# The merged stage: mixing ten groups behind instead of twelve, and two strips between the last group's steps

**Trace summary.** How to read it: one execution, slowest core, us unless ns; L and a number is a source line. 1 busy time by engine, 2 the same in 40 slices (tenths; PEclk the granted TensorE clock), 3 DMA queues, 4 the chain that set the end, 5 groups by cost and what they waited for, 6 DMA issues and landing times. The chain is left out here.

```text
span 11188.2 us, 143599 instructions
## 1 busy us (share of the span) xinstructions
PE 9206.5 (82%) x47174; PEld 3900.1 (35%) x47174; DVE 9461.2 (85%) x10783; ACT 7809.1 (70%) x5262; POOL 4962.5 (44%) x1540
## 2 busy tenths in 40 slices
PE   0499996888869999999999999996688876666666
PEld 0133332444424444444444444442344432222222
DVE  9777777999957888888888888885799988888888
ACT  0477776999847777777777777773699975555555
POOL 0377774444412222222222222220344449999998
PEclk9999998999989999999999999997899997777777
DMA  9566665666624666666666666666566668777776
GB/s 376 217 229 230 230 230 188 242 243 239 231 63 116 209 207 209 209 209 209 208 209 209 209 209 210 209 210 231 217 241 244 239 229 286 273 272 274 275 273 229
DMA packets 776600, 2528.62 MB, mean 226 GB/s; under 512 B 62064, under 2 KB 464880, under 8 KB 596208
## 3 DMA queue, kind: packets, MB, share of 16 engines
q1 hardware_dynamic: 776560, 2528.15, 65.9%
HBM read 1579.99 MB, written 947.91 MB: 226 GB/s over the span
## 5 line engine op out<-in xcount | busy, mean ns | idle before, releaser
L1336 PE MATMUL ft_psb<-ft_col_m,ft_zh 128*128 128x512 f16 x8192 | 2436.5, 379 | 0.0
L748 POOL TENSOR_TENSOR l_up_lo<-l_exact,l_up_hi 128x2304 f16<-128x2304 f32 x256 | 1129.4, 4412 | 1744.2 <-ACT l_exact L736 1744.2
L1064 PE MATMUL sp_ps<-sp_h,sp_woff 128*128 128x512 f32 x2048 | 1229.8, 756 | 746.0 <-DVE sp_res L1120 737.1
L1394 POOL CAST ft_xh<-ft_raw 128x2048 f16<-128x2048 f32 x128 | 241.9, 1890 | 3537.5 <-DVE ft_raw L1491 3537.5
L775 PE MATMUL l_ps<-l_up_hi,l_w_hi 128*64 128x512 f16 x3072 | 1192.1, 388 | 446.8 <-DVE l_down_lo L846 445.5
L1336 PE MATMUL ft_psb<-ft_col_m,ft_zl 128*128 128x512 f16 x4096 | 1552.4, 379 | 0.0
L522 PE MATMUL l_ps<-l_pad,l_wt 128*64 128x512 f32 x6144 | 1321.6, 593 | 37.8 <-POOL l_pad L423 37.8
L736 ACT ACTIVATE l_up_hi<-l_raw,l_n_bias,l_n_scale 96x2304 f16<-96x2304 f32 (+1 forms) x512 | 1182.0, 2309 | 196.0 <-DMA l_raw<-x_dram 120.6
L1325 PE MATMUL ft_psa<-ft_row_m,ft_xh 128*128 128x512 f16 x4096 | 1223.5, 380 | 81.9 <-POOL ft_xl L1396 42.5
L1485 DVE SCALAR_TENSOR_TENSOR ft_zl<-ft_psa,ft_zh 128x1024 f16<-128x1024 f32 x512 | 624.2, 1219 | 690.1 <-ACT ft_zh L1406 690.1
L775 PE MATMUL l_ps<-l_down_hi,l_w_hi 128*64 128x512 f16 x3072 | 1192.8, 388 | 0.0
(11 more groups left out here) (262 smaller groups left out, 20887.1 us busy)
## 6 DMA issues: line engine op xcount, KB each, us to landing
l_raw<-x_dram SPq DMA_DIRECT2D x256, 1280.0 KB, 7.3
x_dram<-l_res SPq DMA_DIRECT2D x256, 1024.0 KB, 4.8
ft_pair<-both_dram SPq DMA_DIRECT2D x256, 1024.0 KB, 7.8
l_raw<-in_xr SPq DMA_DIRECT2D x128, 1280.0 KB, 7.2
xs_raw<-in_xr SPq DMA_DIRECT2D x128, 1024.0 KB, 4.8
ft_raw<-x_dram SPq DMA_DIRECT2D x512, 256.0 KB, 8.3
both_dram<-ft_mg SPq DMA_DIRECT2D x512, 256.0 KB, 7.1
both_dram<-ft_an SPq DMA_DIRECT2D x512, 256.0 KB, 3.3
```

Of the source, the lines that this page charges most:

```text
L748: nc.gpsimd.tensor_tensor(inside(up_lo[k][:, :]), exact[k % 2][:, :, :], inside(up_hi[k][:, :]), ALU.subtract).then_inc(lo_done, 1)
L1064: ins = nc.tensor.matmul(ps[:, half, a, j, :], woff[:, a, :], hb[k][:, at:at + 512], start=True, stop=True)
L1336: ins = nc.tensor.matmul(ps_b[:, i % 2, pc, :], z[i][:, wc, im * W + pc * P:im * W + (pc + 1) * P], col_m[:, half, wc, 1 - im:3 - im, :].r ...
L1394: nc.gpsimd.tensor_copy(xh[k][:, :, :, :], raw[k][:, :, :, :]).then_inc(xh_ready, 1)
```

**Timings so far.**

| what | value |
|---|---|
| measured time, median of 3 | 11187.13 us |
| time of the profiled execution | 11190.34 us |
| span of its trace | 11188.2 us |
| TensorE busy, whole span | 9206.5 us (82%) |
| VectorE busy, whole span | 9461.2 us (85%) |
| merged stage, first to last column matmul (L1336) | 3192 to 7667 us |
| one group, with no strip mixed in it (GpSimd's casts at 3466.53 and 3501.61) | 35.08 us |
| one group with a strip mixed (its casts at 7535.75 and 7570.83) | 35.08 us |
| TensorE busy, 3620 to 7500 us | 3880.00 of 3880.00 us, granted clock 1.00 |
| TensorE busy, 7725 to 7866 us (the loop of last strips) | 71.91 of 141.00 us, granted clock 0.60, DMA share 0.84 |
| last group's magnitude store, issue on SyncE | 7679.63 us, lasting 2.95 |
| first takes of the strips 117 and 127 on VectorE | 7716.46 and 7855.11 us |
| angle store: issue of its four parts, then median to landing | 2.94 us, 3.3 us |

**Computes.**

```python
def _L2_conv_ref(x, alpha, w):
    Xc = x.astype(jnp.complex64)
    Y = _frft2d(Xc, alpha, alpha)
    out = jnp.concatenate([jnp.abs(Y), jnp.angle(Y) / PI], axis=1)
    out = jnp.einsum('oc,bchw->bohw', w, out)
    return out.astype(x.dtype)
...
x = x + _L2_conv_ref(_gn(x), L2_conv_alpha, L2_conv_w)
x = x + _L3_conv_ref(_gn(x), ...)
```

**Change tried.** LAG becomes 10. Of the ten strips that are left behind the last group, the first two (118 and 119, of sample 14) have their takes and statistics between the last group's steps on VectorE; on SyncE the store of the last group's angle goes behind the store of strip 119's first half and ahead of the first load of strip 120, which is the first strip of the last sample.

```diff
-    LAG = 12
+    LAG = 10
...
             store_ang(NG - 2)
             store_mag(NG - 1)
-            store_ang(NG - 1)
+
             for s in range(NG - LAG, NG):
                 for j in range(2):
                     mix_store(s, j)
+                    if s == NG - STRIPS - 1 and j == 0:
+                        store_ang(NG - 1)
                     if s + 1 < NG:
                         mix_load(s + 1, j)
...
             sides(NG - 1, 1)
+            for j in range(2):
+                mix_take(NG - LAG, j)
+                mix_stats(NG - LAG, j)
             size(NG - 1)
+            mix_take(NG - LAG + 1, 0)
+            mix_stats(NG - LAG + 1, 0)
             ratio(NG - 1, 1)
+            mix_take(NG - LAG + 1, 1)
+            mix_stats(NG - LAG + 1, 1)
             angle(NG - 1)
-            for s in range(NG - LAG, NG):
+            for s in range(NG - LAG + 2, NG):
                 for j in range(2):
                     mix_take(s, j)
                     mix_stats(s, j)
```

**After the run.** About level: a run takes 0.27% less time than it did.

| | before | after |
|---|---|---|
| median | 11186.51 us (10 runs, 11181.82 to 11188.95) | 11156.11 us (10 runs, 11150.00 to 11161.13) |
| ratio, 95% interval | | 0.9973 (0.9963 to 0.9983) |
| profiled execution | 11190.34 us, span 11188.2 | 11161.13 us, span 11159.3 |
| start of the last group's ratio on VectorE | 7687.12 | 7699.93 |
| last group's angle done | 7698.40 | 7712.19 |

The kernel is faster by 30.4 us at the medians. Single runs of one kernel spread over some 10 us, and the interval of the ratio is 11 us to each side, a third of the gain, so the steps inside are read from the traces.

What follows compares the result with a forecast made beforehand. The end was taken as set by the last strips' chain of load, mix, take and store, 13.87 us a strip. The stage ending 26 us earlier, later stages untouched, gave 11187.1 - 26, 11161 us; range 11154 to 11169.

Steps and rivals of the forecast that it cites:

- mixing is free in the groups: Inside the groups: the period stays 35.08 us with or without a strip mixed, so two strips more cost nothing.
- The delay of the last angle: Behind the last group: the ratio waits for strip 119's take, starts 13 us later; angle done at 7712.7, against 7698.4.
- The wait for a store just issued: On SyncE: strip 120's load waits for the last angle's store, 2.9 us of issue and about 3.3 to land.
- The rest of the strips: Last loop, from strip 120's load to the last statistics: stays at 121.2 us, so the stage ends at 7840.
- The way to the other side: In the groups: SyncE's 3.3 us store wait stops 15 samples, 50 us, time 11211; held unlikely, chance of slower 0.03.

**Why the prediction was right.**

The main cause of the gain of 30.4 us (ratio 0.9973, 0.9963 to 0.9983) is the shorter lag. With the lag of ten alone and the old order behind the last group, the kernel took 11158.25 us against 11185.00, 26.8 us less. Two strips left the loop behind the last group, where a strip takes some 13 to 14 us, and went into groups where they cost nothing. The interleaving of two strips with the last group's steps, with the lag kept at twelve, changed nothing: 11186.13 against 11185.00 us. The 3.6 us between the two gains, 30.4 and 26.8 us, are within the noise.

**That mixing is free in the groups** held. A group takes 35.08 us with a strip and without, and the last group's cast starts at 7605.64 us, against 7605.91 before. TensorE is busy 252.27 of 280 us in groups without a strip and 3880.00 of 3880.00 us in groups with one, at the same period: the strip's matmuls go into a gap of 3.5 us a group that was there before. A busy share of 100% would have said, wrongly, that a strip can't come for nothing. What sets the 35.08 us was not tried.

**The delay of the last angle** was forecast to a microsecond. In the old order the first strip that is not yet loaded is taken behind the last angle, and the ratio (the first step of the angle) doesn't wait for it. In the new order strip 119's take stands ahead of the ratio, which waits for its load: the ratio was expected at 7700.2 us and started at 7699.93, the angle was expected done at 7712.7 and was at 7712.19, the next load was expected at about 7719 and went out at 7718.00. What this delay costs was tried by taking strip 119 behind the angle and issuing the angle's store ahead of that strip's stores: the ratio then started at 7690.00, strip 120 was loaded at 7707.91, and the kernel took 11148.65 us, 7.5 us below the changed kernel's 11156.11 at the medians. The trace shows the earlier start plainly; the size of the gain is rough, as the intervals overlap. In the old order the first load of the last loop stands behind the last angle, in the new order the angle stands behind a load, and only in this third order do the two run side by side.

**The wait for a store just issued.** The strip of the last sample can't be loaded before the last angle has landed; 3.3 us were expected behind the issue, 2.8 were seen, and 3.7 with strip 119 behind the angle. The Trainium skill, "DMA: Bandwidth & Descriptors", section "Anatomy of one DMA — SWDGE (gpsimd) path", puts most of a DMA's fixed part of about 2.0 us down to the receipt of the last write, since the semaphore can't fire before the bytes have landed; the 2.8 us here, on SyncE's queue and counted from the end of the last of four issues, agree with a wait of that order; how much of that was data still moving, no row here shows.

**The rest of the strips** was the term that was off: from strip 120's load to the last statistics the prediction took 121.2 us over from the kernel before, and the changed kernel needed 116.0 (7718.00 to 7833.99). In the traces of the other kernels it was 115.6 with the lag alone, 120.8 with the interleaving alone and 113.7 with strip 119 behind the angle. In the changed kernel's trace five of the seven intervals between the first takes of two strips are of 13.0 to 13.4 us and two are of 14.0 and 15.7; in the kernel before, over the same strips, one is of 12.8 and six are of 13.8 to 15.2. Why is open: both traces with a lag of twelve have the longer time and the three with ten the shorter, but one trace of each kernel doesn't tell whether that is steady or the executions differ. The stage therefore ended at 7833.99 us, not at the forecast 7840, and 32.3 us earlier in the traces, not 26, and the spans differ by 28.9 us, as the last stage, which the change doesn't touch, took 3.1 us longer in the trace after (first to last offset matmul, 1971.3 against 1968.2 us); it lies between 1967.0 and 1971.3 us in all five traces. The forecast of 11161 us was 4.9 us above the median, inside its range.

**The way to the other side**, that SyncE's new wait for the angle store once for a sample would hold up the groups and make the kernel slower, 11211 us, did not come. The wait is there, 36.8 us in 14 waits, but the period stays 35.08 us over the whole stage. SyncE, which also waits 1930.3 us for angles there, is not what sets it.

**What to carry to other kernels.**

Work that trails a pipeline is paid in full behind it, so first shorten the lag: it costs nothing as long as the period of the loop doesn't change, and that is read from a row that comes once a turn, not from the busy share of an engine. Ask also how short the lag can be. With ten, the load of a sample's first strip stands directly behind the store of that sample's last angle on SyncE; with less and the same order of issues it would wait for a store that is not issued yet. Don't put work that is still being loaded into the waits of the last chain: an in-order engine that waits for a load there delays the chain behind it, and here two strips interleaved with the lag of twelve gained nothing. Work that is already loaded is not free there either: strip 118 alone started the ratio some 3 us later (7690.00 against 7686.70). A place for it inside one of the chain's own waits was not tried. When a store and a dependent load meet at such an edge, look at which chain feeds the store, and let it go first.

**What the runs showed of the hardware that was not expected.**

In the loop of the last strips, at a granted clock of 0.62 on average, most sets of the eight mixing matmuls of a half take 3.68 us and the others from 3.1 us up, against 1.94 us in the groups at 1.00. VectorE's waits there end with these matmuls, which in turn wait for the load of `old`:

```profile
3550.18 1.94 PE L1350 MATMUL ft_psa<-ft_pair,ft_wmix 128*64 128x512 f32 x8
```

```profile
7693.69 3.68 PE L1350 MATMUL ft_psa<-ft_pair,ft_wmix 128*64 128x512 f32 x8 [23.20 <-DMA ft_old<-x_dram]
7698.61 1.94 PE L1350 MATMUL ft_psa<-ft_pair,ft_wmix 128*64 128x512 f32 x8 [1.24 <-DMA ft_old<-x_dram]
7725.53 3.68 PE L1350 MATMUL ft_psa<-ft_pair,ft_wmix 128*64 128x512 f32 x8 [24.98 <-DMA ft_old<-x_dram]
7730.51 3.68 PE L1350 MATMUL ft_psa<-ft_pair,ft_wmix 128*64 128x512 f32 x8 [1.31 <-DMA ft_old<-x_dram]
```

The ratio of the two, 1.9, is near that of TensorE's two clock levels, 2.4 and 1.2 GHz. The granted clock around the rows agrees: 0.50 from 7725.4 to 7729.3 us and 1.00 from 7698.5 to 7700.6. TensorE had been idle 23.20 us before the slow set at 7693.69 and 24.98 us before the one at 7725.53; the set behind the first ran at the full clock, and the set behind the second did not.

An empty pipeline did not make a load quicker. The first load of strip 120 takes 11.2 us from issue to take in the changed kernel (7718.00 to 7729.24), where no other strip was under way, and 11.1 us in the kernel before (7745.08 to 7756.22), in the middle of the loop. A half has one buffer, so its next load goes out only behind its take, and this sets the pace of the loop: 11.2 us of load and matmuls, 1.3 of the take and 0.5 to the next issue (7731.00) make the 13.0 us from the first take of strip 120 to that of strip 121.
